# Attention in a decoder layer: the softmax maxima of four score tiles put into the bank by ScalarE instead of a product

## What was changed

In tiles 5, 6, 9 and 10 of every step the fourth product is left out. Instead SyncE writes the eight rows of `M` that hold maxima to memory and reads their diagonal blocks back, repeated over all 128 partitions, into `seed`. ScalarE copies `seed` into the bank ahead of the tile (tiles 5 and 6 after the exponential of tile 4, tiles 9 and 10 after that of tile 8), and the three products that are left add to what stands there. The place of one piece pair in tiles 6 and 7 moves, and the normalisation of the chunk before comes after tile 8, not tile 4.

```diff
@@ -474,13 +474,15 @@
 RUNS = (range(0, 5), range(5, 9), range(9, KT))
 HIGH, LOW_QUERY, LOW_KEY, MAXIMA = range(4)
 VALUES = (range(0, 3), range(3, 9), range(9, KT))
-PIECE_AT = {1: (0, 1), 2: (1, 2), 3: (2, 3), 4: (3, 4), 5: (0, 1), 6: (1, 2), 7: (2, 3), 8: (3, 4),
+PIECE_AT = {1: (0, 1), 2: (1, 2), 3: (2, 3), 4: (3, 4), 5: (0, 1), 6: (2, 3), 7: (3, 4), 8: (3, 4),
             9: (0, 1), 10: (0, 1), 11: (1, 2), 12: (2, 3)}
 SHORT = 8
 LATE_PAIR = 10
+SEEDED = (5, 6, 9, 10)
+SEEDS_AFTER = {4: (5, 6), 8: (9, 10)}
 DIVIDE_AFTER = (8, 8, 16, 16)
 SEEN = {3: 4, 5: 6, 7: 8, 9: 10, 11: 12}
-NORM_AFTER = 4
+NORM_AFTER = 8
 RING = 8
 
 
@@ -520,6 +522,8 @@
         o_raw = sb("o_raw", [P, QC])
         oT = sb("oT", [P, PAIRS, QC])
         M = sb("M", [P, QC], F32R)
+        seed = sb("seed", [P, 2 * QC])
+        maxima_rows = nc.dram_tensor("scratch_maxima", (2, QT * (QC + P)), F32, kind="Internal").ap()
         st6 = sb("st6", [P, QT, 6])
         mv3 = sb("mv3", [P, QT, 2])
         ve3 = sb("ve3", [P, QT])
@@ -542,6 +546,7 @@
         p_wo, v_r, v_mv3, g_shift3, a_x2 = sem("p_wo"), sem("v_r"), sem("v_mv3"), sem("g_shift3"), sem("a_x2")
         v_rsum, v_mask = sem("v_rsum"), mem["v_mask"]
         v_link3, g_link3 = sem("v_link3"), sem("g_link3")
+        d_mrows, d_seed, a_seed = sem("d_mrows"), sem("d_seed"), sem("a_seed")
         mem.update(p_pv=p_pv, v_add=v_add, g_add=g_add, p_wo=p_wo, v_r=v_r, v_o=v_o, a_av=a_av)
 
         def rows_of(t):
@@ -564,13 +569,27 @@
             x2_tiles = io["x2"].rearrange("(t p) n -> p t n", p=P)
             sp.dma_start(wo[:], io["wo"].rearrange("(k p) n -> p k n", p=P)).then_inc(d_wo, 16)
             sp.dma_start(x1[:], x1_tiles[:, 0:QT, :]).then_inc(d_x1c, 16)
-            for c in range(CHUNKS):
-                if c > 0:
+
+            def maxima(S):
+                rows = maxima_rows[:, 0:QT * QC].rearrange("h (i q) -> h i q", i=QT)
+                blocks = maxima_rows.rearrange("h (i q) -> h i q", i=QT)[:, :, 0:P]
+                sp.wait_ge(v_mT, S + 1)
+                at_least(sp, d_seed, S * 16)
+                for h in range(2):
+                    sp.dma_start(rows[h], M[h * DH:h * DH + QT, :].bitcast(F32)).then_inc(d_mrows, 16)
+                sp.wait_ge(d_mrows, (S + 1) * 32)
+                at_least(sp, a_seed, S * len(SEEDED))
+                sp.dma_start(seed[:].rearrange("p (h i q) -> p h i q", h=2, i=QT), blocks.partition_broadcast(P)).then_inc(d_seed, 16)
+
+            for S in range(STEPS):
+                c, p = divmod(S, PAIRS)
+                maxima(S)
+                if p == 1 and c > 0:
                     sp.wait_ge(a_x2, c * QT)
                     sp.dma_start(x2_tiles[:, (c - 1) * QT:c * QT, :], x1[:]).then_inc(d_x2, 16)
                     sp.wait_ge(d_x2, c * 16)
                     sp.dma_start(x1[:], x1_tiles[:, c * QT:(c + 1) * QT, :]).then_inc(d_x1c, 16)
-                if c < CHUNKS - 1:
+                if p == 2 and c < CHUNKS - 1:
                     sp.wait_ge(p_q, c * PAIRS + PAIRS - 1)
                     sp.dma_start(x1T[:], io["x1T"].rearrange("(k p) n -> p k n", p=P)[:, :, (c + 1) * QC:(c + 2) * QC]
                                  ).then_inc(d_x1Tc, 16)
@@ -632,6 +651,11 @@
                         act.wait_ge(g_add, before * G_ADDS + max(old, 1))
                 act.activation(probs[0:r, place(S, t)], st[g % 2][0:r, :], ACT.Exp, scale=DH ** -0.5).then_inc(a_probs, 1)
 
+            def place_seed(S, t):
+                act.wait_ge(d_seed, (S + 1) * 16)
+                act.wait_ge(a_probs, S * KT + t - 1)
+                act.activation(st[(S * KT + t) % 2][:], seed[:], ACT.Copy).then_inc(a_seed, 1)
+
             def copy_av(S):
                 act.wait_ge(p_pv, (S + 1) * KT)
                 at_least(act, v_o, S * DIVS)
@@ -653,6 +677,8 @@
                     act.wait_ge(mem["d_x1"], 16 * CHUNKS)
                 for t in range(KT):
                     exp(S, t)
+                    for later in SEEDS_AFTER.get(t, ()):
+                        place_seed(S, later)
                     if p == 1 and t == NORM_AFTER and c > 0:
                         norm(c - 1)
             copy_av(STEPS - 1)
@@ -660,6 +686,7 @@
         def vector_part(dve):
             def max_rows(S):
                 dve.wait_ge(p_mT, S + 1)
+                at_least(dve, d_mrows, S * 32)
                 dve.tensor_tensor(M[:].rearrange("p (i q) -> p i q", i=QT), mx[1][:, 0:P].unsqueeze(1).to_broadcast([P, QT, P]),
                                   mask[:].unsqueeze(2).to_broadcast([P, QT, P]), ALU.mult).then_inc(v_mT, 1)
 
@@ -803,14 +830,20 @@
                     at_least(pe, v_lo, S)
                 if part == MAXIMA and t == 0:
                     pe.wait_ge(v_mT, S + 1)
-                mm = pe.matmul(st[g % 2][0:r, h * QC:(h + 1) * QC], w, q, start=(part == 0), stop=(part == MAXIMA))
-                if part == MAXIMA:
+                last = LOW_KEY if t in SEEDED else MAXIMA
+                mm = pe.matmul(st[g % 2][0:r, h * QC:(h + 1) * QC], w, q, start=(part == 0 and t not in SEEDED),
+                               stop=(part == last), skip_group_check=t in SEEDED)
+                if part == last:
                     mm.then_inc(p_qk, 1)
 
             def tile(S, t, first_piece):
 
-                at_least(pe, a_probs, S * KT + t - 1)
-                for slot in range(4 if first_piece is None else 5):
+                parts = 3 if t in SEEDED else 4
+                if t in SEEDED:
+                    pe.wait_ge(a_seed, S * len(SEEDED) + SEEDED.index(t) + 1)
+                else:
+                    at_least(pe, a_probs, S * KT + t - 1)
+                for slot in range(parts if first_piece is None else parts + 1):
                     for h in range(2):
                         if first_piece is None or slot < PIECE_AT[t][h]:
                             score(S, t, slot, h)
```

## What the kernel has to compute

```python
scale = DIM_HEAD ** (-0.5)                       # 8 heads of 64
q, k, v = ...                                    # (8, 2048, 64), (8, 1601, 64), (8, 1601, 64)
scores = jnp.einsum('bhnd,bhmd->bhnm', q, k) * scale
attn = jax.nn.softmax(scores, axis=-1)
out = jnp.einsum('bhnm,bhmd->bhnd', attn, v)
out = out.transpose(0, 2, 1, 3).reshape(b, n, HIDDEN)
return out @ Wo + bo
```

## Where the time went without the edit

| | us |
| --- | --- |
| kernel, median of 3 runs (lowest to highest) | 881.26 (881.13 to 881.49) |
| the profiled execution's own time | 881.37 |
| its span in the trace | 879.6 |
| TensorE busy (97% of the span) | 855.2 |
| VectorE busy | 568.5 |
| GpSimd busy, of it the additions of exponentials | 562.8, 443.4 |
| ScalarE busy, of it the exponentials (208) | 363.2, 212.6 |
| maxima products on TensorE (416 records, two at a time) | 101.2 |

### One profiled run, no edit

How to read it: one execution, slowest core, us unless ns; L and a number is a source line. 1 busy time by engine, 2 the same in 40 slices (tenths; PEclk the granted TensorE clock), 3 DMA queues, 4 the chain that set the end, 5 groups by cost and what they waited for, 6 DMA issues and landing times.

```text
span 879.6 us, 12720 instructions
## 1 busy us (share of the span) xinstructions
PE 855.2 (97%) x4798; PEld 505.5 (57%) x4798; DVE 568.5 (65%) x1149; ACT 363.2 (41%) x510; POOL 562.8 (64%) x366
## 2 busy tenths in 40 slices
PE   9998899999999999999999999999999999999994
PEld 4654555555555455555455556554478898885441
DVE  4798757667666677676677675774677746335553
ACT  3254344434435445443445443544446224323332
POOL 0354298898896898896988986989400153333444
PEclk9999999999999999999999999999999999999998
DMA  9213300000001100000100000104079211484420
GB/s 266 76 48 99 118 1 1 25 1 1 1 1 36 37 1 1 1 1 3 45 25 1 1 1 1 48 1 168 7 178 354 92 49 49 144 282 121 130 71 23
DMA packets 44140, 55.12 MB, mean 63 GB/s; under 512 B 3624, under 2 KB 35120, under 8 KB 44080
## 3 DMA queue, kind: packets, MB, share of 16 engines
q1 hardware_dynamic: 37840, 46.16, 16.7%
q0 software_dynamic: 2688, 6.31, 2.0%
q10 hardware_dynamic: 3552, 1.84, 0.7%
HBM read 36.44 MB, written 18.89 MB: 63 GB/s over the span
## 4 chain that ended last, share of the span: by engine, by line
PE 90%; DVE 7%; issue 1%; POOL 1%; ACT 1%; POOLq 0%; DVEq 0%
PE st L806 24%; PE av L828 21%; PE mx L792 8%; PE bg L1442 4%; PE bu L1442 4%; PE bt L1451 4%; PE bgu L1731 3%; PE misc L773 3%; PE misc L845 2%; PE bank_a L392 2%; PE bank_a L415 1%; PE bgu L1728 1%; PE br L1451 1%; PE mx L859 1%; PE misc L859 1%; PE by L1731 1%
## 5 line engine op out<-in xcount | busy, mean ns | idle before, releaser
L611 POOL TENSOR_TENSOR accG<-accG,probs 128x1024 f32<-128x1024 f32 (+1 forms) x170 | 405.0, 2383 | 38.8 <-ACT probs L633 23.8
L633 ACT ACTIVATE probs<-st 128x1024 f32<-128x1024 f32 (+1 forms) x208 | 212.6, 1025 | 203.2 <-PE st L806 197.5
L678 DVE TENSOR_REDUCE mxp<-mx 128x1 f32<-128x512 f32 x360 | 232.0, 686 | 60.1 <-PE mx L792 54.5
L828 PE MATMUL av<-probs,V 128*64 128x512 f32 (+1 forms) x832 | 191.7, 598 | 0.0
L792 PE MATMUL mx<-K_hi,Q_hi 64*128 64x512 f32 (+1 forms) x480 | 137.9, 380 | 0.0
L828 PEld LDWEIGHTS av<-probs,V 128*64 128x64 f32 (+1 forms) x832 | 55.5, 136 | 105.7 <-issue 83.9
L806 PE MATMUL st<-Q_hi,K_hi 64*128 64x512 f32 (+1 forms) x416 | 112.9, 444 | 0.9 <-ACT probs L633 0.9
L792 PEld LDWEIGHTS mx<-K_hi,Q_hi 64*128 64x128 f32 x480 | 73.8, 184 | 51.8 <-issue 26.8
L806 PE MATMUL st<-M,ones_r 64*128 64x512 f32 (+1 forms) x416 | 101.2, 393 | 0.0
L806 PE MATMUL st<-Q_hi,K_lo 64*128 64x512 f32 (+1 forms) x416 | 96.6, 393 | 0.0
L806 PE MATMUL st<-Q_lo,K_hi 64*128 64x512 f32 (+1 forms) x416 | 94.5, 394 | 0.0
(11 more groups left out here) (259 smaller groups left out, 1305.7 us busy)
## 6 DMA issues: line engine op xcount, KB each, us to landing
w_gate_up<-in_gate_up SPq DMA_DIRECT2D x4, 2048.0 KB
w_down<-in_down SPq DMA_DIRECT2D x2, 2048.0 KB, 9.6
scratch_sorted_x<-zero SPq DMA_DIRECT2D x6, 514.0 KB, 8.2
xs<-scratch_sorted_x SPq DMA_DIRECT2D x24, 128.5 KB, 2.3
scratch_base<-zero SPq DMA_DIRECT2D x6, 512.0 KB, 9.4
base<-scratch_base SPq DMA_DIRECT2D x24, 128.0 KB, 2.1
xring<-in_x SPq DMA_DIRECT2D x4, 512.0 KB, 8.9
scratch_x1b<-xT SPq DMA_DIRECT2D x4, 512.0 KB, 2.9
```

The lines of the kernel that those rows point to most:

```text
L611: pool.tensor_tensor(total[0:r], so_far[0:r], probs[0:r, place(S, t)], ALU.add).then_inc(g_add, 1)
L633: act.activation(probs[0:r, place(S, t)], st[g % 2][0:r, :], ACT.Exp, scale=DH ** -0.5).then_inc(a_probs, 1)
L678: dve.tensor_reduce(mxp[:, F % 2, h * QT + i, j:j + 1], mx[h][:, 0:kn], AX.X, ALU.max).then_inc(v_mx, 1)
L828: mm = pe.matmul(av[h * DH:(h + 1) * DH, :], V[0:r, t, (2 * p + h) * DH:(2 * p + h + 1) * DH], probs[0:r, place(S, t), h * QC:(h + 1) * QC ...
```

## Measured

About level: a run takes 0.4% less time than it did.

The kernel takes 878.04 us (median of 7 runs, 877.27 to 880.21) against 881.29 us before (median of 7 runs, 881.13 to 882.0): a ratio of 0.996 with a 95% interval of 0.995 to 0.9969. It is 3.3 us faster; the prediction was 9 us faster.

The account below looks back on a forecast made before the run. TensorE was taken to bound the attention, busy all 28.00 of 28 us. Removed products, 15 us over 16 steps, were cut by waits for exponentials to about 10 us gained, giving 872 us, range 865 to 881 us.

Parts of the forecast that it names:

- What is removed: Maxima products of four tiles per step, both heads: four pairs at 0.24 us, 0.9 us a step, 15 us over 16 steps.
- What is added: ScalarE gets four 128x1024 copies a step, 4.4 us in all, in its spare room; the two transfers arrive just in time.
- priced at 1.09 us each: Each ScalarE copy of 128x1024 was priced like one of its exponentials, 1.09 us; two copies would end near 345.1.
- The 1 to 2 us that the first step was to lose: In the first step, loads ahead of the repeat may cost 1 to 2 us once.
- The rival: Repeated maxima land 2 us or more late, tile 5 waits 1.5 us in 16 steps: 895 us; slower by over 0.2%: 0.13.
- about 0.3 us of gain per run of tiles and not 0.46, two runs a step: Shorter tiles meet the score-bank wait sooner, so each run gains about 0.3 us: 0.6 to 0.7 a step, 10 us in all.
- this tie to the exponentials: Within a run two score banks tie TensorE to the exponentials; tile 7's first load had waited 0.18 us for one.
- the 6 to 7 estimated: Both transfers of the maxima, to memory and back repeated, were to take 6 to 7 us of the 8.3 us available.

## Review

### Why the prediction was wrong

The forecast was 872 us, a gain of 9 us; the kernel took 878.04, a gain of 3.3. The direction was right and so was the mechanism of the saving, but one of the two places where it was to be earned gave nothing, because the pieces moved with the change made VectorE's reductions, and so the end of that run of tiles, 0.23 us later. The time lies inside the stated range of 865 to 881 us, but for a reason that the forecast did not name. A "run of tiles" (5 to 8, or 9 to 12) is the stretch of a step from the first weight load of these tiles to the first load of the values behind them; there are two in each of the 16 steps, and the last step has no pieces. Point by point:

- **What is removed.** A left-out pair of maxima products (one for each of two heads) was put at 0.24 us of TensorE. That holds: in tiles 5 and 6 of the kernel after, pairs of products stand 0.22 to 0.25 us apart (345.68, 345.90, 346.13). The Trainium skill has the ground for it (TensorE: Matmul & The Clock Gate, Part 3, Packing small matmuls): products on different row groups of the array run at the same time. The trace agrees, two heads' products of 512 columns in 0.23 us.
- **What is added.** The copies, the two transfers and the moved normalisation were expected to cost nothing after the first step. They do: in the step that begins at 333 us the repeat of the maxima over 128 partitions lands 3.6 us after its issue and 2.8 us before its copy, the copies end 0.6 us before tile 5 starts, and the stretch of values ahead of that tile is 3.10 us before and after. The steps that hold the moved normalisation gained 0.24 to 0.26 us (from 32.58 us to 32.34 in one of them), no less than the others. The copies were priced at 1.09 us each from a pair of exponentials of which the second had also waited for its products; two copies took 1.97 us. The 1 to 2 us that the first step was to lose did not come either: there the repeat landed 3.7 us after its issue at 107.16, 1.2 us before the copy at 112.10. ScalarE waited for it once, 0.3 us in the last step. The rival, a repeat that lands too late in every step, did not occur.
- **The step that failed: "about 0.3 us of gain per run of tiles and not 0.46, two runs a step".** The run of tiles 9 to 12 gained 0.23 us, the run of tiles 5 to 8 gained 0.00. This is the main cause. The change also put the pieces of tiles 6 and 7 one slot later (a slot is the place of one pair of products within a tile), which the forecast did not price at all. TensorE's pieces go through two banks that VectorE empties at 0.65 us a piece, and in this run four pairs of pieces follow one another, one in each tile; tile 7's pair one slot later makes the fifth and sixth reductions and then the last piece 0.23 us later, and the run ends with that piece. With the pieces put back at their old places and nothing else altered the kernel took 874.33 us instead of 878.04, the run 5.11 us instead of 5.34. With the new places alone put into the kernel before it took 885.02 us instead of 881.46, the run 5.57 us instead of 5.34. The left-out products and the moved places cancelled in that run, 15 times 0.23 us, 3.5 us.
- **The size of the rest.** 0.3 us was an upper guess; it is 0.23 per run of tiles. Two pairs of products are left out in a run, but only one counts. The exponential of tile 9 and the weight loads that begin tile 11, before and after, show it:

```profile
357.71 2.19 ACT L633 ACTIVATE probs<-st 128x1024 f32<-128x1024 f32 x2 [5.91 <-PE st L806]
...
358.79 0.19 PEld L806 LDWEIGHTS st<-Q_hi,K_hi 64*128 64x128 f32 x2 [0.41 <-ACT probs L633]
```

```profile
357.23 2.03 ACT L652 ACTIVATE probs<-st 128x1024 f32<-128x1024 f32 x2 [4.14 <-PE st L834]
...
358.31 0.19 PEld L834 LDWEIGHTS st<-Q_hi,K_hi 64*128 64x128 f32 x2 [0.53 <-ACT probs L652]
```

  From the run's start (356.00 and 355.75) the exponential starts at 1.71 and 1.48 us, tile 11 at 2.79 and 2.56. Tile 9's scores are ready 0.23 us sooner, so its exponential starts and frees the bank for tile 11 0.23 us sooner. Tile 10 is shorter too, but TensorE then waits longer for the same bank, 0.53 us and not 0.41. The forecast had read this tie to the exponentials and bent the gain too little for it. With each reduction over half of its columns and each exponential over the first head alone (all products kept; one execution of each kernel) the two runs of tiles gained 0.41 and 0.34 us from the change.
- **The sum.** Forecast: 32 runs of tiles at 0.3 us, about 10 us. Shown: 17 runs of tiles at 0.22 us, 3.75 us (15 runs of tiles 9 to 12 and both of the last step), and 15 at nothing. The lost 15 are 4.5 us of the difference, the size of the others 1.4 us.
- **What misled.** In a window of 28 us in the middle of the attention of the kernel before VectorE was busy 18.8 us, 67%, and I took that as room. It is an average over tiles and values: within the run of tiles 5 to 8 VectorE was busy 4.05 of 5.34 us, 76%, and the four reductions of tiles 5 and 6 stood back to back, 2.68 us. The sign was there before the change: tile 6's second piece had already waited 0.19 us for VectorE (347.23 in the timeline of the kernel before).

### What to carry to other kernels

Work that several engines pass through small rings has its own limit in each stretch; take the busy share of every partner within the stretch, not over the step, and look there for work that already waits (here 0.19 us), since the share alone, 76%, would not have shown the limit. When products leave an interleaved list, the places of what is left are part of the change: price each move by where the consumer's chain is tight (here one slot in one tile was 0.23 us a step, as much as the saving in that run), and keep the producer of a tight chain as early as its bank allows. Two shortened tiles in a row behind a two-bank ring need not both count: here only one shortened the run of tiles (0.23 of 0.46 us), as TensorE already waited 0.41 us for the reader of the bank.

### What the runs showed that was not expected

The repeat of the maxima to all 128 partitions, 512 KB in pieces of 512 bytes, landed in 4.0 us (3.6 to 4.9); the two transfers together, from the end of the maxima at 334.32 to the landing near 339.7, took 5.4 us, less than the 6 to 7 estimated, and no other stretch of the step grew beside them. The start of the attention scattered by 3 us between executions of kernels with the same code ahead of it (102.0 to 105.2 us), as much as the whole effect of this change: a comparison of two single spans would not have settled it.
